# Experts' rows scattered with addition into the output itself, with a wait on the tile ahead only where its expert is another

## The edit

The two tables, the load back, the five additions and the five stores are gone. `x` is stored to `out` as it was to the first table, and every scatter adds into `out`. Padding slots point past the end of `out` and a bounds check drops them; before, they were added to 128 spare rows. Scatter p still waits for the landing of tile p - 2. A number in `order` says whether it also waits for tile p - 1 (another expert) or only for tile p - 3 (the same expert); VectorE works it out, and GpSimd loads it into a register ahead of each scatter.

```
-        def table_of(p):
-            return (p % 2, p // 2) if p < ALONE else (0, p - ALONE // 2)
-        def load_back(eng, b):
-            eng.wait_ge(s_added[b], 16 * (ALONE // 2 if b else ETILES - ALONE // 2))
-            eng.wait_ge(s_eo, EMOST * 10)
-            for n in range(GROUPS):
-                eng.dma_start(back[:, b, n, :, :], flat(add_tab[b], n)).then_inc(s_back[n], 16)
...
     # SyncE
-                sp.dma_start(flat(add_tab[1], e), zero[...]...).then_inc(s_sums, 16)
-            for b in range(2):
-                sp.dma_start(add_tab[b][N:N + 128, :], x_in[0:128, :]).then_inc(s_sums, 16)
...
-                    sp.dma_start(add_tab[0][P * c + rows.start:P * c + rows.stop, :], x[rows, c, :]).then_inc(s_sums, 16)
+                    sp.dma_start(out[P * c + rows.start:P * c + rows.stop, :], x[rows, c, :]).then_inc(s_stored, 16)
...
-            load_back(sp, 0)
-            for n in range(GROUPS):
-                sp.wait_ge(s_total, n + 1)
-                sp.dma_start(flat(out, n), back[:, 0, n, :, :]).then_inc(s_outst, 16)
-            sp.wait_ge(s_outst, 16 * GROUPS)
+            for b in range(2):
+                sp.wait_ge(s_added[b], 16 * ((ETILES + 1 - b) // 2))
...
     # GpSimd
+            g_.iota(landed[:], pattern=[[16, (ETILES - 1) // 2], [0, 2]], base=16, channel_multiplier=0)...
...
             def add_rows(p, b):
+                others = 16 * ((p + 1) // 2)
+                if p > 2:
+                    others = pool.value_load(order[0:1, p:p + 1], min_val=16, max_val=8 * (ETILES + 1))
                 pool.wait_ge(s_yo, p + 1)
-                to, count = table_of(p)
-                wait_if(pool, s_added[to], 16 * count)
+                wait_if(pool, s_added[b], 16 * (p // 2))
+                wait_apart(pool, s_added[1 - b], others, s_pool_tick)
                 nc.gpsimd.indirect_dma_start(
-                    add_tab[to], bass.IndirectOffsetOnAxis(ap=sidx[:, p:p + 1], axis=0),
-                    yo[:, b, :], None, compute_op=ALU.add).then_inc(s_added[to], 16)
+                    out, bass.IndirectOffsetOnAxis(ap=sidx[:, p:p + 1], axis=0),
+                    yo[:, b, :], None, bounds_check=N - 1, oob_is_err=False, compute_op=ALU.add).then_inc(s_added[b], 16)
...
     # ScalarE, in scale(p, b)
-                wait_if(act, s_added[table_of(p - 2)[0]], 16 * (p // 2))
+                wait_if(act, s_added[b], 16 * (p // 2))
...
     # VectorE, after sidx
+            link(v.tensor_tensor(same[:], before[:, 1, 1:ETILES], before[:, 1, 0:ETILES - 1], ALU.is_equal))
+            v.scalar_tensor_tensor(order[:, 1:ETILES], same[:], -16.0, landed[:], ALU.mult, ALU.add).then_inc(s_order, 1)
...
-            for n in range(GROUPS):
-                to = back[:, 0, n, :, :].rearrange("p a d -> p (a d)")
-                dve.wait_ge(s_back[n], 32)
-                v.tensor_tensor(to, to, back[:, 1, n, :, :].rearrange("p a d -> p (a d)"), ALU.add).then_inc(s_total, 1)
```

More of the change, by code:

```diff
@@ L60 @@
 TB = 128
-GROUPS = 5
 XD = 6
-ALONE = 32
 EMOST = -(-CAP // TB)
@@ L127, in build @@
         y_tab = nc.dram_tensor("y_tab", [N, D], F32).ap()
-        add_tab = [nc.dram_tensor(f"add_tab{b}", [N + 128, D], F32).ap() for b in range(2)]
         iota_f = sb("iota_f", [128, 256])
@@ L262, in build @@
         sidx = sb("sidx", [128, ETILES], U32)
+        landed = sb("landed", [1, ETILES - 1], I32)
+        same = sb("same", [1, ETILES - 1])
+        order = sb("order", [1, ETILES], I32)
         at_expert = sb("at_expert", [1, ETILES], I32)
@@ L270, in build @@
         hT = hidden_rows(128, [2, 2, 128])
-        back = carve(region)(128, [2, GROUPS, 4, 250])
         ps = ctx.enter_context(nc.psum_tensor("ps", [128, 8, 512], F32))
@@ L380, in build @@
         s_added = [sem(f"s_added{b}") for b in range(2)]
-        s_sums = sem("s_sums")
+        s_order = sem("s_order")
+        s_stored = sem("s_stored")
         s_egate = sem("s_egate")
@@ L384, in build @@
         s_at = sem("s_at")
-        s_back = [sem(f"s_back{n}") for n in range(GROUPS)]
-        s_total = sem("s_total")
-        s_outst = sem("s_outst")
         block = ctx.enter_context(nc.Block())
@@ L437, in in_two @@
                 eng.dma_start(to[rows], of[rows]).then_inc(done, 16)
-        def table_of(p):
-            return (p % 2, p // 2) if p < ALONE else (0, p - ALONE // 2)
-        def flat(tab, n):
-            return tab[0:N, :].rearrange("n d -> (n d)").rearrange("(p g a d) -> p g a d", p=128, g=GROUPS, a=4)[:, n, :, :]
-        def load_back(eng, b):
-            eng.wait_ge(s_added[b], 16 * (ALONE // 2 if b else ETILES - ALONE // 2))
-            eng.wait_ge(s_eo, EMOST * 10)
-            for n in range(GROUPS):
-                eng.dma_start(back[:, b, n, :, :], flat(add_tab[b], n)).then_inc(s_back[n], 16)
         @block.sync
@@ L513, in _ @@
                 load_second(e)
-                sp.wait_ge(s_acc, HALF * PEEL + 24 * e + 16)
-                sp.dma_start(flat(add_tab[1], e), zero[:, 0:D // 2].unsqueeze(1).broadcast_to([128, 4, D // 2])[:, :, 0:250]).then_inc(s_sums, 16)
-            for b in range(2):
-                sp.dma_start(add_tab[b][N:N + 128, :], x_in[0:128, :]).then_inc(s_sums, 16)
             sp.wait_ge(s_acc, TILES)
@@ L590, in _ @@
             g_.memset(no_edge[:], 0.0)
-            g_.iota(spare_i[:], pattern=[[0, ETILES]], base=N + 1, channel_multiplier=1).then_inc(s_pool_const, 1)
+            g_.iota(spare_i[:], pattern=[[0, ETILES]], base=N + 1, channel_multiplier=1)
+            g_.iota(landed[:], pattern=[[16, (ETILES - 1) // 2], [0, 2]], base=16, channel_multiplier=0).then_inc(s_pool_const, 1)
             link(g_.memset(step_diff[:], 0.0))
@@ L687, in _ @@
             pool.wait_ge(s_sidx, 1)
-            pool.wait_ge(s_sums, 16 * (2 * NC + 2 + GROUPS))
+            pool.wait_ge(s_stored, 16 * 2 * NC)
+            pool.wait_ge(s_order, 1)
             for p in range(ETILES):
@@ L936, in _ @@
                 scale(p, p % 2)
-            load_back(act, 1)
         @block.vector
```

## The computation

```
x = x + gnn(layernorm(x), src, dst, ...)      # 1250 nodes x 512, 21250 edges
y = layernorm(x)                              # the second half, which the change touches
gates = softmax(y @ w_gating)                 # 16 experts; each token takes its best two
# an expert takes at most 312 tokens; w1[e] is 512x256, w2[e] is 256x512, float32
for e in experts:
    rows = tokens that chose e
    x[rows] += gate[rows] * (relu(y[rows] @ w1[e]) @ w2[e])
return x
```

## Baseline

| what | value |
|---|---|
| median of three runs | 895.75 us (894.97 to 899.38) |
| the profiled execution's own time, its span | 894.83 us, 893.1 us |
| granted TensorE clock, mean of the span | 0.949 of full |
| TensorE, VectorE, ScalarE, GpSimd busy | 84%, 75%, 52%, 54% |
| the 35 scatters on GpSimd, busy | 55.4 us |
| stage of the expert tiles and what follows | from about 706 us to 893 us |

### Profiler output for the unedited kernel

The page is one execution under the profiler, slowest core; times in us unless marked ns, Lnnn a source line. Parts: engine busy times, 40 slices in busy tenths (PEclk is TensorE's granted clock), DMA queues, the critical chain, the costliest instruction groups (busy, mean ns, idle before and its releaser), DMA issues.

```text
span 893.1 us, 16004 instructions
## 1 busy us (share of the span) xinstructions
PE 751.8 (84%) x3804; PEld 409.2 (46%) x3850; DVE 671.3 (75%) x1904; ACT 464.7 (52%) x1338; POOL 486.1 (54%) x481
## 2 busy tenths in 40 slices
PE   0676479999999999999999899998966599999960
PEld 0652134444444444444444344445744566666640
DVE  8899659999999999999999899997744522222212
ACT  0479656666766666666666666664353022222220
POOL 9100177777777777777777777730000246556520
PEclk9998979999999999999999999999977599999995
DMA  9239333344444444444444433451552188666658
GB/s 209 64 97 261 98 102 101 102 125 126 137 134 135 131 128 124 124 124 135 135 145 134 138 101 101 101 107 59 200 186 70 58 252 187 127 124 124 120 114 300
DMA packets 57734, 119.18 MB, mean 133 GB/s; under 512 B 10091, under 2 KB 25151, under 8 KB 57415
## 3 DMA queue, kind: packets, MB, share of 16 engines
q0 software_dynamic: 28560, 69.91, 31.5%
q1 hardware_dynamic: 27865, 46.09, 16.9%
q10 hardware_dynamic: 1272, 2.73, 0.9%
HBM read 88.76 MB, written 25.22 MB: 128 GB/s over the span
## 4 chain that ended last, share of the span: by engine, by line
DVE 34%; PE 30%; issue 14%; DMA 8%; DVEq 4%; ACT 3%; POOL 3%; another core or an unknown queue 2%; ACTq 0%; SPq 0%; POOLq 0%
PE ps L1580 7%; PE ps L1599 6%; DVE big L1099 6%; DVE big L1126 4%; DVE big L1103 4%; DVE big L1097 4%; DVE big L1094 4%; PE ps L1437 3%; DMA big<-node_tab,big 3%; ACT big L783 2%; PE ps L1423 2%; DMA add_tab<-big,sidx 2%; DMA x<-in_x_dram 2%; PE ps L1567 2%
## 5 line engine op out<-in xcount | busy, mean ns | idle before, releaser
L642 POOL DMA_INDIRECT big<-node_tab,big x185 | 193.7, 1047 | 56.9 <-issue 43.9
L1437 PE MATMUL ps<-big,onehot 128*64 128x256 f32 x1480 | 200.3, 391 | 20.9 <-ACT onehot L832 12.7
L1423 PE MATMUL ps<-wf,big 128*128 128x512 f32 x370 | 201.9, 628 | 4.5 <-DVE big L1072 2.7
L821 ACT ACTIVATE big<-big 128x128 f32<-128x128 f32 x555 | 181.1, 391 | 15.7 <-DVE big L1094 15.6
L1437 PEld LDWEIGHTS ps<-big,onehot 128*64 128x64 f32 x1480 | 93.8, 136 | 157.4 <-issue 115.2
L632 POOL DMA_INDIRECT big<-edge_tab,idx x144 | 138.5, 962 | 43.9 <-issue 24.7
L1126 DVE TENSOR_TENSOR big<-big,ps 128x512 f32 x185 | 125.3, 677 | 1.3 <-DVE big L1126 0.4
L673 POOL DMA_INDIRECT big<-y_tab,eidx x35 | 34.3, 979 | 125.1 <-DVE eidx L1287 114.8
L1099 DVE TENSOR_TENSOR big<-ps,big 128x384 f32<-128x384 f32 x185 | 101.2, 547 | 0.0
L682 POOL DMA_INDIRECT add_tab<-big,sidx x35 | 55.4, 1582 | 67.8 <-ACT big L930 57.2
L801 ACT COPY big<-ps 128x128 f32<-128x128 f32 x47 | 12.5, 265 | 153.3 <-PE ps L1407 150.4
(11 more groups left out here) (248 smaller groups left out, 1130.3 us busy)
## 6 DMA issues: line engine op xcount, KB each, us to landing
big<-in_L_ffn_w_dram SPq DMA_DIRECT2D x32, 512.0 KB, 5.2
big<-zero SPq DMA_DIRECT2D x1, 5120.0 KB, 31.2
big<-node_tab,big POOLq DMA_INDIRECT x185, 3.5
add_tab<-zero SPq DMA_DIRECT2D x5, 500.0 KB
big<-add_tab ACTq DMA_DIRECT2D x5, 500.0 KB, 6.8
big<-add_tab SPq DMA_DIRECT2D x5, 500.0 KB, 5.4
out_dram<-big SPq DMA_DIRECT2D x5, 500.0 KB, 5.2
edge_tab<-big SPq DMA_DIRECT2D x1, 2380.0 KB
```

The costliest lines, as they stand in the source:

```text
L642: nc.gpsimd.indirect_dma_start(xg[:, slot, :, :].rearrange("p a c -> p (a c)"), None, node_tab, bass.IndirectOffsetOnAxis(ap=rec_u[:, m4, ...
L821: ins = nc.scalar.activation(msg[:, t, 5 + i, :], msg[:, t, 8, :], ACT.Copy, scale=rec[:, m4, t, R_U + i:R_U + i + 1])
L1423: mm(ps[:, t % 2, :], h[:, b, 128 * t:128 * t + 128], wf2[:].rearrange("p g c -> p (g c)"), start=True, stop=False)
L1437: ins = mm(ps[COLS * half:COLS * half + COLS, 2 + t, 256 * part:256 * part + 256], lanes, msg[:, t, 4 * half + 2 * part:4 * half + 2 * par ...
```

## Forecast, written ahead of the run

The prediction took TensorE to set the pace among the expert tiles, followed by a tail of some 28 us. It summed 895.75 - 22.6 (tail) + 1 (lag) to about 874 us, range 868 to 882.

## Timing with the edit

Change in run time: -2.3%.

The changed kernel takes 874.75 us, the median of four runs (872.0 to 876.02), beside 896.25 us for the kernel before with a fourth run. The ratio to the kernel before is 0.977, with a 95% interval of 0.975 to 0.979.

| stretch | before | after | gained |
|---|---|---|---|
| start of the span to the first token gather | 706.6 us | 703.6 us | 3.0 us |
| first token gather to the end of tile 0's second product | 15.1 us | 15.1 us | 0 |
| from there to the end of tile 34's second product | 142.8 us | 140.9 us | 1.9 us |
| from there to the end of the span | 28.6 us | 10.7 us | 17.9 us |

The account below looks back on a forecast made before the run.

Parts of the forecast that it names:

- The tail that is left: After the last scaling: one scatter starting about 0.5 us later, landing in 4.8 us, ending at 870.5 us; 22.6 us saved.
- nothing ahead of the tail gains: Before the last scaling: the forecast counted no saving there, only 1 us of lag from the new wait.
- TensorE's pace of 4.24 us a tile: Among the expert tiles: TensorE sets the pace, scatters start 4.24 us apart, and GpSimd idles about 2.6 us before each.
- The lag from the new wait: Among the expert tiles: little lag gathers, the two `yo` buffers hide about 4 us of it; 1 us allowed.
- pairs of 8.9 us: Two tiles of one expert: scatters need 8.9 us a pair against TensorE's 8.5 us.
- 3.5 us forecast: Second tile of the same expert: its scatter may start some 3.5 us after the one ahead.
- 5.4 us forecast: Where the expert changes: 4.8 us of landing plus about 0.6 us of issue between scatter starts, instead of 4.24 us.
- The strongest rival: Expert tiles: pairs take 10.3 us, sixteen lose about 29 us, TensorE stalls, about 901 us; chance of over 0.5% slower 0.03.
- Slower additions into the output: Scatters: named with register loads and the bounds check as what brings a pair to 10.3 us; no size of its own.
- a forecast of 22.6 - 1: Whole span: 22.6 us saved in the tail, less 1 us allowed for lag from the new wait.

## Afterwards

### Why the forecast time was near, and which steps of it missed

The kernel is faster, 874.75 us against 896.25 us, because the tail behind the last product shrank from 28.6 us to 10.7 us: the two queued scatters, the load back, the additions and the stores are gone. With a load and a store of the output put back behind the last landing, 9.7 us of it returned (884.5 us). The other 8 us or so were not put back alone; in the traces the last scatter began 7.6 us after the last scaling before the change, and 0.9 us after it.

- **The tail that is left was mis-sized.** It was put at 0.5 us of issue and one median landing of 4.8 us, so that the span would end 5.3 us after the last scaling. It ends 9.9 us after it. The last scatter, of an empty tile, lands after 2.7 us; the end is set by GpSimd's drain, an instruction at the end of its program, which ends 7.3 us after its last scatter instruction. The forecast took SyncE's wait for the end, and did not ask which other engine has still to finish. Without the scatters of the three empty tiles the drain starts 9.7 us earlier and the kernel takes 865.7 us. So the tail gave 17.9 us and not 22.6 us.
- **That nothing ahead of the tail gains was wrong.** The expert tiles start 3.0 us earlier in the trace: at 703.6 to 704.2 us in the four traces without the zero stores and copies that the second table needed (1 MB), at 706.3 to 707.7 us in the three with them. Why is open. In two of these three one gather of the graph part came late behind the stores and left a lag of 1.8 to 1.9 us, in the third it left none. The timed runs did not resolve the stores' effect (875.3 us with them put back).
- **That TensorE's pace of 4.24 us a tile would stay was wrong too.** It was read from the last tiles, where no token gather stands between the scatters; in the middle the pace was 4.29 us, and GpSimd was idle for 1.4 us ahead of a scatter and not 2.6 us. Nor was it the pace of TensorE's matmuls. In the kernel before, TensorE's load of the register with the place of an expert's weights took 0.92 us in the median, in front of the first product, and held it up; after the change it takes 0.30 us and tiles take 4.10 us. With the load moved one tile ahead in the kernel before, and nothing else changed, tiles took 4.10 us as well and the kernel 889.3 us, 4.9 us less.
- **The lag from the new wait was put at 1 us, from pairs of 8.9 us.** A pair, the two tiles of an expert, takes 7.8 to 8.0 us in the middle: 3.18 us within an expert (3.5 us forecast) and 4.6 to 4.9 us where the expert changes (5.4 us forecast). The forecast took the median landing of 4.8 us there, but the scatter that is waited for is that of a padded tile, whose padding is now dropped, and it lands after 3.6 to 3.9 us. So a pair takes less than TensorE's 8.2 us, and lag shrinks along the tiles. But TensorE still lost 140.9 - 137.8 = 3.1 us against the tiles with the load moved and the two tables kept, most of it in one stall of 2.5 us near tile 8. Two things meet there. The first three scatters queue 6.3 and 5.8 us apart, as the wait of the first tiles is a constant that demands the tile ahead whatever its expert. And the scatter of tile 4, which went out 1.6 us after the last loads of expert weights, landed after 7.4 us; the kernel before has a landing of 7.7 us beside the same loads and no stall. That the lag and the slow landing together cause the stall is read from the traces; neither was tried alone.
- **The strongest rival was a real mechanism, not at work here.** It was said that at 10.3 us a pair TensorE stalls behind the buffers and the gain is lost, at about 901 us (its own figures give 902). With every scatter made to wait for the one ahead a pair takes 10.4 us and the kernel 914.4 us. What keeps it off is the rule that a scatter waits for the tile ahead only where the expert changes. Slower additions into the output, which the rival also named, don't show: a landing takes 4.6 us in the median, 4.8 us before.

The sum of the trace is 3.0 + 5.0 - 3.1 + 17.9 = 22.8 us against a forecast of 22.6 - 1. The start of the tiles and TensorE's pace, 8.0 us together, were not seen; the tail was put 4.7 us too short, and the lag 2.1 us too small. These errors nearly cancel, and the time came out near by luck; what the forecast had right is that the tail goes and that the rule by expert keeps the new wait from eating the gain.

### What to carry to other kernels

When the last step of a kernel is cut off, look up on every engine what it still does when its own work is over: an engine whose end was hidden behind the step that goes may set the new end. A wait that keeps two scatters apart is worth splitting by whether their rows can meet at all; here waiting only where the expert changes takes 875 us, and waiting always 914 us. A steady pace is not yet the engine's own: compare it with the sum of its instructions, and look for a register load, or another instruction of the sequencer, in front of the one that starts late.

### What the runs showed of the hardware

- GpSimd's drain at the end of the program ended 7.3 to 7.4 us after its last scatter instruction in every trace (from 874.4 to 881.6 us before, from 862.7 to 870.0 us after, from 853.0 to 860.4 us without the empty tiles' scatters), whether that scatter moved rows or none. It lasted 9.04 to 9.12 us; SyncE's lasted 7 ns.
- The row of a scatter lasts 1.55 to 1.65 us, but its landing comes 2.7 to 7.4 us after its start; in the run where every scatter waits, scatters followed one another by 4.2 to 4.6 us and 5.7 to 6.0 us in turn among the middle tiles. The Trainium skill's page "Perfetto Trace Analysis", section "DMA Instruction — SWDGE (GPSIMD)", says that such a row ends when the descriptors are written and not when the data has moved; the trace agrees, 1.55 us against 2.7 us even where nothing is moved.
- A scatter whose slots point past the end of the table lands sooner: after 2.7 us for an empty tile, where the kernel before, which added such slots to spare rows, took 4.7 us for its last, empty tile.
- TensorE's register load took 0.30 us in some places and up to 0.99 us in others. In the kernel before, most slow ones began 0.4 to 0.5 us after a gather of GpSimd did, and ended 1.4 us after that gather's start. With the load moved ahead, those that began 0.75 to 0.9 us after the gather's start took 0.39 to 0.66 us, and most ended 1.4 us after it too. Why is open; the last three loads in the kernel before were slow (0.87 to 0.99 us) with no such gather.
- A 500 KB store to HBM and two 256 KB copies within HBM, issued together beside gathers, were followed some 9 us later by a wait of VectorE for a gather, of 2.7 and 2.8 us in two traces and of 0.39 us in a third. The four single 500 KB stores ahead of them, in the same stage, left no such lag in the kernel before.
